# One more pair's keys made ahead of time, and attention products behind the scores, in a gated two-layer kernel

**Profile.** How to read it: one execution, slowest core, us unless ns; L and a number is a source line. 1 busy time by engine, 2 the same in 40 slices (tenths; PEclk the granted TensorE clock), 3 DMA queues, 4 the chain that set the end, 5 groups by cost and what they waited for, 6 DMA issues and landing times.

```text
span 1231.9 us, 18504 instructions
## 1 busy us (share of the span) xinstructions
PE 1157.8 (94%) x6428; PEld 1003.8 (81%) x6428; DVE 823.0 (67%) x1876; ACT 470.6 (38%) x1109; POOL 319.3 (26%) x189
## 2 busy tenths in 40 slices
PE   8989979887888899999999999999999997999998
PEld 7768868777777788988888898888889886788886
DVE  4865787667676666665666666566666677777775
ACT  4642244343333434343334434333443433422221
POOL 3340223131213133231313323131332311122221
PEclk9999999999899899999999999999999999999999
DMA  8330112121212011110101111010111001222221
GB/s 306 118 119 24 35 29 88 39 69 38 77 38 68 21 52 42 52 51 21 51 21 51 42 51 51 21 51 21 51 42 51 26 26 52 103 102 79 78 100 68
DMA packets 25849, 74.74 MB, mean 61 GB/s; under 512 B 3792, under 2 KB 5840, under 8 KB 25696
## 3 DMA queue, kind: packets, MB, share of 16 engines
q1 hardware_dynamic: 25616, 74.38, 18.4%
q10 hardware_dynamic: 208, 0.04, 0.0%
HBM read 68.12 MB, written 6.29 MB: 60 GB/s over the span
## 4 chain that ended last, share of the span: by engine, by line
PE 83%; DVE 9%; ACT 4%; issue 3%; POOL 1%; DVEq 0%; POOLq 0%
PE psum L1169 24%; PE psum L1171 23%; PE psum L1170 23%; PE psum L1367 3%; DVE R L754 3%; ACT R L529 3%; PE psum L1368 3%; PE psum L1321 2%; PE psum L1322 2%; PE psum L1310 2%; DVE RAW L1001 2%; DVE xT_lo L754 1%; PE psum L1193 1%; PE psum L1186 1%; DVE X L935 1%
## 5 line engine op out<-in xcount | busy, mean ns | idle before, releaser
L754 DVE TENSOR_TENSOR R<-psum,R 128x512 fp32r<-128x512 f32 (+1 forms) x249 | 165.0, 686 | 159.5 <-ACT R L529 159.1
L475 POOL TENSOR_TENSOR R<-RAW,R 128x1024 fp32r<-128x1024 f32 x64 | 154.8, 2419 | 408.7 <-ACT R L529 408.7
L529 ACT ACTIVATE R<-psum 128x512 fp32r<-128x512 f32 (+1 forms) x249 | 141.1, 597 | 270.9 <-PE psum L1171 251.4
L529 ACT ACTIVATE R<-RAW 128x1024 fp32r<-128x1024 f32 (+2 forms) x189 | 147.2, 792 | 252.6 <-DVE RAW L1001 153.7
L1169 PE MATMUL psum<-xT_hi,R 128*128 128x512 f32 x432 | 169.0, 391 | 5.0 <-DVE xT_lo L754 5.0
L1170 PE MATMUL psum<-xT_lo,R 128*128 128x512 f32 x432 | 168.7, 390 | 0.0
L1171 PE MATMUL psum<-xT_hi,R 128*128 128x512 f32 x432 | 168.4, 390 | 0.0
L1169 PE MATMUL psum<-R 128*128 128x512 f32 x384 | 154.1, 401 | 7.3 <-DVE R L754 3.1
L1170 PE MATMUL psum<-R 128*128 128x512 f32 x384 | 152.0, 396 | 0.0
L1171 PE MATMUL psum<-R 128*128 128x512 f32 x384 | 152.0, 396 | 0.0
L1169 PE MATMUL psum<-R,cT 128*128 128x256 f32 x512 | 147.7, 289 | 2.3 <-POOL R L475 2.3
(11 more groups left out here) (130 smaller groups left out, 2239.4 us busy)
## 6 DMA issues: line engine op xcount, KB each, us to landing
RAW<-in_weights SPq DMA_DIRECT2D x64, 512.0 KB, 4.2
RAW<-in_words SPq DMA_DIRECT2D x11, 773.0 KB, 4.3
RAW<-in_scales SPq DMA_DIRECT2D x11, 768.0 KB, 5.7
k_early<-kst SPq DMA_DIRECT2D x16, 256.0 KB, 2.1
kst<-k_early SPq DMA_DIRECT2D x16, 256.0 KB, 2.7
kraw<-in_weights SPq DMA_DIRECT2D x8, 256.0 KB, 5.6
RAW<-in_ctxT SPq DMA_DIRECT2D x4, 512.0 KB, 6.8
RAW<-in_ctx SPq DMA_DIRECT2D x1, 2048.0 KB, 15.9
```

Source lines behind the costliest of these rows:

```text
L475: pool.tensor_tensor(w_lo[k], RAW1[:, k * BLK:(k + 1) * BLK], w_hi[k].bitcast(F32), ALU.subtract).then_inc(w_ready[k], 1)
L529: return act.activation(o, i, ACT.Copy, **k)
L754: return dve.tensor_tensor(o, a, b.bitcast(F32), ALU.subtract)
```

**Starting point.**

| what | value |
|---|---|
| time, median of 3 runs | 1235.17 us (1229.79 to 1235.47) |
| the profiled execution's own time | 1234.02 us |
| its span in the profile | 1231.9 us |
| TensorE matmul, busy | 1157.8 us, 94% |
| VectorE, busy | 823.0 us, 67% |
| ScalarE, busy | 470.6 us, 38% |
| GpSimd, busy | 319.3 us, 26% |
| chain that ended last, by engine | TensorE 83%, VectorE 9%, ScalarE 4%, issue 3%, GpSimd 1% |

**Task.**

```python
x = x + tanh(g_xattn[0]) * L0_attention(ctx, ctx, layernorm(x))
x = x + tanh(g_ffn[0]) * L0_gated_low_rank(layernorm(x))
x = x + tanh(g_xattn[1]) * L1_xattn(layernorm(x), ctx, mask, bias, ...)
x = x + tanh(g_ffn[1]) * L1_ffn(layernorm(x))      # silu(x W1) * (x W3), then W2

def L1_xattn(hidden, ctx, ...):                    # b = 8, lq = lk = 128, D = 512, H = 32, DH = 128
    h_q = (rmsnorm(hidden) @ w_q.T).reshape(b, lq, H, DH)
    h_k = (ctx @ w_k.T).reshape(b, lk, H, DH)      # needs the context alone
    h_v = (ctx @ w_v.T).reshape(b, lk, H, DH)
    score = softmax(where(mask, einsum('bqhd,bkhd->bhqk', h_q, h_k) + bias, -inf))
    attn = einsum('bhqk,bkhd->bqhd', score, h_v)
    return attn.reshape(b, lq, H * DH) @ w_out.T
```

**Patch.** The keys of pairs 1 to 5 are now made ahead, 20 tiles in place of 16: 18 in the first layer, partly between the transposes of its tiles (`TILE_STEPS`), and the last two in the second unit of pair 0, as its fills. In early pairs, `scores` now comes before `attend`; the attention products get PSUM banks 1 and 2 (`av`), which an early pair doesn't need for keys, and their sum goes to a buffer of its own (`asum`), after the row maxima on VectorE and after the exponentials on ScalarE. The scores then wait for the maxima of the unit before, and the transposes for the sum of the products. At the start there are 26 warming transposes in place of 44, the first two parts of the context are split before the routing keys, and these are multiplied after the first four key steps. The order of loads, stores and splits in the first layer follows.

```diff
@@ -56,14 +56,16 @@
-WARM_START = 44
+WARM_START = 26
 HALF_STAGES = (ROUTE, SCORES_T)
-EARLY = 4
+EARLY = 5
 EARLY_TILES = 4 * EARLY
 EARLY_FIRST = 4
-EARLY_STEPS = {(LN1_T, 1): 4, (CONTEXT, 0): 6, (CONTEXT, 1): 4, (LN2_T, 0): 11, (ROUTE, 0): 5, (LN2_T, 1): 2,
-               (ROUTE, 1): 3, (EXPERTS, 0): 6, (EXPERTS, 1): 7}
+EARLY_LAST = EARLY_TILES - 2
+EARLY_STEPS = {(LN1_T, 1): 2, (CONTEXT, 0): 7, (CONTEXT, 1): 4, (LN2_T, 0): 11, (ROUTE, 0): 5, (LN2_T, 1): 2,
+               (ROUTE, 1): 4, (EXPERTS, 0): 4, (EXPERTS, 1): 5}
+TILE_STEPS = {LN1_T: 1, LN2_T: 1}
@@ -155,6 +157,8 @@
         sc = psum[:, 3:5, :].rearrange("p k (a w) -> p (k a) w", a=2)
+        av = psum[:, 1:3, :].rearrange("p k (a w) -> p (k a) w", a=2)
+        asum = kraw[:, 0, :].rearrange("p (b q) -> p b q", b=HB)
@@ -276,6 +280,8 @@
         def bank(g):
+            if g == 0:
+                return 5
             if g < grp(LN3_T, 0):
@@ -292,6 +298,8 @@
         def early_bank(n):
+            if n >= EARLY_LAST:
+                return (5, 1)[n - EARLY_LAST]
             return (0, 1, 6, 7)[n] if n < EARLY_FIRST else n % 2
...
@@ -454,7 +472,7 @@
-            const_lows(DC, (2, 3), lambda c: c_hi[:, 2 * c:2 * c + 2, :], lambda c: c_lo[:, 2 * c:2 * c + 2, :],
+            const_lows(DC - 2, (2, 3), lambda c: c_hi[:, 2 * c:2 * c + 2, :], lambda c: c_lo[:, 2 * c:2 * c + 2, :],
                        lambda c: rawC[:, 2 * c:2 * c + 2, :])
...
@@ -553,12 +573,14 @@
+            ctxT_hi(0)
+            ctxT_hi(1)
             act.wait_ge(ld_small, 48)
...
             copy(g_hi, PS[bank(0)][:, 0:DC * NE].rearrange("p (c e) -> p c e", c=DC)).then_inc(hi0, 1)
-            for c in range(DC):
-                ctxT_hi(c)
+            ctxT_hi(2)
+            ctxT_hi(3)
             normalise(1, 0)
...
@@ -585,39 +609,37 @@
-            ctx_hi(0)
-            ctx_hi(1)
-            early_out(4)
+            for c in (2, 3, 0, 1):
+                ctx_hi(c)
             exps0(0)
-            ctx_hi(2)
-            ctx_hi(3)
             probs0(0)
-            early_out(5)
+            early_out(6)
             exps0(1)
             probs0(1)
-            early_out(6)
+            early_out(7)
             act.wait_ge(ld_ab, 16)
...
                 copy(ab_part(0)(c), RAW1[:, c * 1024:(c + 1) * 1024]).then_inc(const_hi, 1)
-                if c in (1, 3):
-                    early_out(7 + c // 2)
+                if c in (0, 2):
+                    early_out(8 + c // 2)
             normalise(2, 0)
-            early_out(9)
+            early_out(10)
             for b in range(HB):
                 hi_T(grp(LN2_T, b), b, xT_hi)
+            early_out(11)
             normalise(2, 1)
-            early_out(10)
-            early_out(11)
+            early_out(12)
+            early_out(13)
             for b in range(HB, B):
                 hi_T(grp(LN2_T, b), b, xT_hi)
-            early_out(12)
+            early_out(14)
+            early_out(15)
             for b in range(B):
                 if b == 4:
-                    early_out(13)
+                    early_out(16)
+                    early_out(17)
                 act.wait_ge(gate_max, b + 1)
                 act.activation(eg[:, b, :], sc0[:, b, :], ACT.Exp, bias=negmax[:, b:b + 1]).then_inc(gate_exp, 1)
-            early_out(14)
-            early_out(15)
             for b in range(B):
...
@@ -682,11 +704,12 @@
                         hi_T(grp(LN3_T, 5), 5, xT_hi)
-                    if u > 0 or not first:
+                    if not early and (u > 0 or not first):
                         attended(i, u)
...
                         hi_T(grp(LN3_T, 7), 7, xT_hi)
+                        early_out(EARLY_LAST)
                     if u in V_FILLS and not (first and u == 0):
@@ -696,6 +719,10 @@
                     exped.then_inc(exp_s, 1)
+                    if first and u == 1:
+                        early_out(EARLY_LAST + 1)
+                    if early:
+                        attended(i, u, asum)
                     if u == 3 and last:
@@ -789,19 +816,20 @@
+            ctxT_lo(0)
+            ctxT_lo(1)
             dve.wait_ge(hi0, 1)
...
             sub(g_lo, PS[bank(0)][:, 0:DC * NE].rearrange("p (c e) -> p c e", c=DC), g_hi).then_inc(drained, 1)
-            ctxT_lo(0)
-            ctxT_lo(1)
             input_stats(0)
...
             for b in half(0):
+                if b == 2:
+                    norm_shift(1, 1)
                 lo_T(grp(LN1_T, b), b, xT_hi, xT_lo)
-            norm_shift(1, 1)
             for b in half(1):
@@ -818,7 +846,7 @@
                     for c in range(2):
-                        dve.wait_ge(const_hi, DC + c + 1)
+                        dve.wait_ge(const_hi, DC + 2 + c + 1)
                         sub(c_lo[:, 2 * c:2 * c + 2, :], rawC[:, 2 * c:2 * c + 2, :],
@@ -994,14 +1022,21 @@
-            def attended(i, u):
+            def attended_sum(i, u, out=E, halves=sc):
+                dve.wait_ge(pv_done, i * 4 + u)
+                dve.tensor_reduce(out, halves.rearrange("p b (s q) -> p b q s", s=2), AX.X, ALU.add
+                                  ).then_inc(pv_summed, 1)
+
+            def attended_lo(i, u, summed=E):
                 h, t = unit((u - 1) % 4)
                 at = slice(HALF * t, HALF * t + HALF)
-                dve.wait_ge(pv_done, i * 4 + u)
-                dve.tensor_reduce(E, sc.rearrange("p b (s q) -> p b q s", s=2), AX.X, ALU.add).then_inc(pv_summed, 1)
                 dve.wait_ge(at_hi_s, i * 4 + u)
-                sub(at_lo[:, h, at].rearrange("p (a b) -> p a b", a=HB), E,
+                sub(at_lo[:, h, at].rearrange("p (a b) -> p a b", a=HB), summed,
                     at_hi[:, h, at].rearrange("p (a b) -> p a b", a=HB)).then_inc(at_lo_s, 1)
+
+            def attended(i, u):
+                attended_sum(i, u)
+                attended_lo(i, u)
@@ -1065,15 +1100,19 @@
                             lo_T(grp(LN3_T, b), b, xT_hi, xT_lo)
-                    if u > 0 or not first:
+                    if not early and (u > 0 or not first):
                         attended(i, u)
...
                     outs = [] if first and u == 1 else list(O_FILLS.get(u, []))
-                    for k in outs[0:1]:
+                    for k in () if early else outs[0:1]:
                         add_out(i, k, first)
                     maxima(u)
+                    if early:
+                        attended_sum(i, u, asum, av)
+                        for k in outs[0:1]:
+                            add_out(i, k, first)
                     if first and u == 0:
@@ -1085,6 +1124,8 @@
                     normed(u)
+                    if early:
+                        attended_lo(i, u, asum)
                     for k in outs[2:4]:
@@ -1194,20 +1235,24 @@
             keep_warm(PS[bank(0)], WARM_START)
-            pe.wait_ge(ld_small, 48)
-            for c in range(DC):
-                last = pe.matmul(PS[bank(0)][:, c * NE:(c + 1) * NE], wqr[:, c * P:(c + 1) * P], kyT,
-                                 start=True, stop=True)
-            last.then_inc(filled, 1)
+
+            def route_keys():
+                pe.wait_ge(ld_small, 48)
+                for c in range(DC):
+                    last = pe.matmul(PS[bank(0)][:, c * NE:(c + 1) * NE], wqr[:, c * P:(c + 1) * P], kyT,
+                                     start=True, stop=True)
+                last.then_inc(filled, 1)
...
                     pe.wait_ge(kw_ready, head + 1)
-                    if n >= EARLY_FIRST:
+                    if n == EARLY_LAST:
+                        pe.wait_ge(fill_free, 3 + fills(0, V_FILLS[0][0], True))
+                    elif n > EARLY_LAST:
+                        pe.wait_ge(k_lo_s, 2)
+                    elif n >= EARLY_FIRST:
                         pe.wait_ge(kst_ready, n - 3 if n < EARLY_FIRST + 2 else n - 1)
-                    elif n == 3:
-                        pe.wait_ge(drained, 1)
                 if n < EARLY_FIRST:
@@ -1226,6 +1271,8 @@
                     early_step(n, c)
+                if c == 0:
+                    route_keys()
@@ -1274,6 +1321,8 @@
                     t = slice(b * P, (b + 1) * P)
+                    if b > HB * h:
+                        early_steps(TILE_STEPS.get(stage, 0))
                     if stage == LN1_T:
...
@@ -1310,7 +1359,7 @@
-            def attend(i, u, first=False):
+            def attend(i, u, first=False, halves=sc):
                 h, t = unit((u - 1) % 4)
@@ -1318,8 +1367,8 @@
                     n = HB * t + b
-                    pe.matmul(sc[:, b, :], v_hi[:, n, v], pp[:, b, :], start=True, stop=False)
-                    last = pe.matmul(sc[:, b, :], v_lo[:, n, v], pp[:, b, :], start=False, stop=True)
+                    pe.matmul(halves[:, b, :], v_hi[:, n, v], pp[:, b, :], start=True, stop=False)
+                    last = pe.matmul(halves[:, b, :], v_lo[:, n, v], pp[:, b, :], start=False, stop=True)
```

(46 more changed lines are left out.)

**Forecast.** TensorE was taken to bound the kernel except in the early pairs, where it waits. New order -10 us, clock -4, fifth pair +1 and work ahead of the loop +3 sum to -10 us: 1225 us, range 1210 to 1237.

**Effect.** Slower: a run takes 0.68% more time than it did.

The changed kernel takes 1241.99 us (median of 6 runs, 1239.78 to 1245.41) where the kernel before takes 1233.61 us: a ratio of 1.0068, 95% interval 1.0034 to 1.0101. The forecast was 1225 us.

What follows compares the result with a forecast made beforehand.

Steps and rivals of the forecast that it cites:

- What bounds the early pairs: Early pairs: TensorE awaits the products' reduction, 37.3 us in 16 waits; behind it in most units a 2.4 us key split.
- The gain of the new order: Four early pairs, scores before attention products: 5 units gain 1.4 us, 11 gain about 0.25, about 10 us less.
- The clock, 4 us less: Early pairs, granted clock 0.93: fewer TensorE gaps should lift it a little, 4 us less.
- The fifth early pair, 1 us more: The later pair made early: its 53.9 us becomes about 54.5, 1 us more.
- The work ahead of the loop, 3 us more: Ahead of the loop: 10.9 us of projection added, 6 us filling idle time, about 2 saved by earlier context splits.
- The strongest way to the other side: Slow key split and 0.93 clock stay, fifth pair +3, projection +11, less 7: 1242 us; slower given 0.10.

**Why the prediction was wrong.**

The prediction said 1225 us, as 10 us less from the new order, 4 us less from a better clock, 1 us more for the fifth early pair, and 3 us more ahead of the loop (10.9 us of projection, less 8 us of idle time filled or saved). The change measured 1241.99 us, 8.4 us more than the 1233.61 us before.

**The main cause.** The five pairs that the change touches take 290.45 us where they took 282.36 us (four early, one later). What holds an early unit in three of four cases is the split of the loaded keys: VectorE needs 2.4 us for it in place of 0.7, because GpSimd splits a weight at that moment, and TensorE stands 2.7 us before the scores and then mostly runs at a low clock. That was so before and is so after, so the new order had little to win. On top, the change made things worse. It turned one more pair into such a pair: with five early pairs in the old order the kernel took 1237.7 us, against 1235.5 us before beside it. And it put an output sum behind the row maxima on VectorE, where TensorE's fills wait for it; with the order alone that was the whole loss, 1240.1 us against 1231.8 us with the sum put back, while in the whole change its share is not settled.

**What bounds the early pairs: right.** The forecast named the key split under GpSimd's weight split as what stands behind the old wait, and so it is. With GpSimd held back until the keys are split, and nothing else, the split took 0.69 us and the kernel 1200.4 us. With ScalarE taking the keys before the weights it took 1191.8 us. The Trainium skill, "SBUF — State Buffer", section "Who interferes with whom", says that a VectorE instruction with two inputs in SBUF contends with a GpSimd instruction that reads SBUF, the one that comes second waiting until the first is done. The trace agrees: in the changed kernel the key split begun at 293.19 us, 0.5 us after GpSimd's of 2.35 us, ended 0.5 us after it. It agrees the other way round too: in the kernel before, where one key split began 0.14 us ahead of GpSimd's, it took 0.73 us, and GpSimd's took 2.83 us in place of 2.4.

**The gain of the new order, 10 us: the step that failed.** It was summed from the waits that the order takes away: 1.4 us in units without the slow split, 0.2 to 0.3 us in the others. The order alone, on the kernel before, made it slower: 1240.1 us, ratio 1.0060 (1.0044 to 1.0077). The waits before the scores did fall, from 37.3 to 32.8 us. But the new order put the row maxima and the sum of the products ahead of the unit's first output sum on VectorE (that sum began at 226.08 us, behind the other, from 224.94 us), so the fourth output tile waited 0.9 us for its bank in 8 units. That sum was in the diff and was not priced. With it back in its old place the order alone took 1231.8 us, ratio 0.9982 (0.9959 to 1.0006), 8 us less, and the whole change 1237.0 us, ratio 1.0022 (0.9993 to 1.0052). VectorE idles 1.8 us on average for the scores (35.2 us in 20 waits, the longest 2.3) at exactly the place from which the sum was taken, so nothing was won by moving it.

The units of the profiled executions show both halves of the sum. A second unit of a pair, without the slow split, took 12.2 us before, 12.3 us with the new order and 11.1 us with the output sum put back: 1.1 us of the 1.4 us forecast, in four units. The fifth such unit (the first of pair 2) got a slow split with the new order, 2.42 us in place of 0.73. A unit with the slow split and the low clock took 15.3 us either way, so the 0.2 to 0.3 us for each did not come. Even with the output sum put back, the order gives 2 us with an interval that reaches zero, not 10.

**The clock, 4 us less: wrong in sign.** The granted clock of the early pairs went from 0.93 to 0.92: in the kernel before, 9 of 16 early units ran at 0.89, in the changed kernel 9 of 20 at 0.89 and 2 at 0.79. Over whole executions it was 0.974 to 0.981 in the six runs of the changed kernel and 0.978 to 0.987 in the runs of the one before that were made beside the experiments. The gap in front of the scores stayed near 2.7 us, and with it the fall. How much hangs on it was measured by filling the gap with 20 idle transposes: clock 1.00, 18.3 us less in the early pairs, 1224.7 us in all, with the same slow splits. The clock can also take back small gains: in the whole change with the output sum put back, the second unit was 1.2 us shorter and the fourth took 16.3 us in four pairs of five, not in two, and twelve runs of that kernel lay between 1227.5 us at clock 0.980 and 1244.6 us at 0.965. The Trainium skill, "TensorE: Matmul & The Clock Gate", section "HAM oscillation — how this bites in real kernels", describes this pattern, there with waits for DMA: a wait in each round, after which the next round starts cold. The trace agrees for most units, with the first matmul of the scores at 0.58 us after the gap, 0.38 us where the clock held. The waits of the page's example are longer than the 2.7 us that stood ahead of the falls here.

**The fifth early pair, 1 us more: mis-sized.** It was priced at 54.5 us, an early pair less the gain that did not come. Five early pairs without the new order took 286.14 us, 57.2 each, against 53.9 us for a later pair: 3.3 us more, and the kernel took 1237.7 us, ratio 1.0033 (1.0012 to 1.0054).

**The work ahead of the loop, 3 us more: on the safe side.** Pair 1 began at 204.51 us in place of 205.16, with 10.9 us of projection added. The idle time and the savings there took it all; how they divide was not measured. This was the part of the change that did what it could.

**The strongest way to the other side: the right number by luck.** The prediction also named how it could come out at 1242 us, and that is the time measured. Its slow key split, its low clock and its 3 us for the fifth pair (3.3 us measured) were right. But it added 11 us for projection that fills no idle time, where the stretch ahead of pair 1 grew by nothing, and it took off 7 us, where the new order cost 6 us. The two errors cancel.

**Why the whole pays nothing.** Projections moved into idle time free TensorE in the early pairs, but there TensorE was waiting already. With the keys split before the weights, the kernel before took 1211.1 us and the changed one 1191.8 us: the same change is then worth 19 us, though TensorE's fills still wait 8.9 us in all for the moved output sum. Putting that sum back with the keys split first was not run.

What stays open is how the loss of 8 us divides: the parts measured alone (0.60% and 0.33%) and the whole (0.68%) agree within their intervals, and the moved sum's share in the whole change lies between nothing and all of it.

**What to carry to other kernels.**

When a wait is taken away, ask at once what ends second: here the old releaser (the sum of the products, done at 409.45 us) ended 1.1 us after the key split (408.32 us), which the order of the matmuls does not shorten. Price every instruction that a reorder moves, not only those it was made for; an output sum that stood in an idle hole for free cost 8 us behind two others, in the kernel before with the new order. And an instruction that takes over three times as long in most of its calls (2.4 for 0.7 us) is a collision: look at what runs beside it, and move the one that isn't urgent.

**What the runs showed of the hardware.**

- Most gaps of 2.7 us in TensorE's work, one in a unit of some 15 us, had a lower clock behind them (granted clock 0.89 in such a unit, scores' matmuls at 0.58 and 0.41 us in place of 0.38 and 0.28), but three fourth units of the changed kernel ran at 1.00 behind the same gap. One gap of 1.8 us had a fall behind it as well (first unit of pair 1, new order alone, 0.89), and one of 1.9 us in the kernel before had none. Gaps of 1.0 us, with GpSimd held back, left the clock at 1.00 over 248 us, and so did gaps of 1.4 us in every unit over 203 us, in the kernel before with the keys split first.
- Idle transposes in a gap paid here: 20 of them, 2.35 us in a gap of 2.7 us, gave 18 us over 15 gaps.
- Whichever of the two colliding subtractions began first kept its time: a key split begun 0.14 us ahead of GpSimd's took 0.73 us and GpSimd's 2.83 us; begun 0.47 us behind, it took 2.42 us and GpSimd's 2.35 us.
- The same subtraction on VectorE is slow by its operands. In the changed kernel's early pairs, by what it reads (L781 is its line; ns, least, median and most):

```profile
L781 DVE TENSOR_TENSOR R<-psum,R x60: 671/684/693, 205.3 to 480.0; 128x512 fp32r<-128x512 f32 x60
L781 DVE TENSOR_TENSOR R<-kst,R x20: 681/2420/2909, 207.3 to 481.4; 128x512 fp32r<-128x512 f32 x20
L781 DVE TENSOR_TENSOR R<-kraw,R x20: 683/685/2885, 216.6 to 491.5; 128x512 fp32r<-128x512 f32 x20
```

With one operand in PSUM it never took more than 0.693 us; with both in SBUF up to 2.9 us. The median tells which one collides with GpSimd in most units.
